# Gathering a group's expert rows into free weight columns and adding them by TensorE in the last block of a two-layer kernel

**Profiler page.** How to read it: one execution, slowest core, us unless ns; L and a number is a source line. 1 busy time by engine, 2 the same in 40 slices (tenths; PEclk the granted TensorE clock), 3 DMA queues, 4 the chain that set the end, 5 groups by cost and what they waited for, 6 DMA issues and landing times. The chain is left out here.

```text
span 1043.2 us, 16740 instructions
## 1 busy us (share of the span) xinstructions
PE 872.7 (84%) x4904; PEld 482.6 (46%) x4904; DVE 825.7 (79%) x1878; ACT 675.0 (65%) x1474; POOL 414.6 (40%) x350
## 2 busy tenths in 40 slices
PE   3899999999689999999999999859897985888502
PEld 1677777775312222222222222236666874876401
DVE  5666667778779898887888898349869979987896
ACT  4787778875257777776777787847253876766220
POOL 4488787777350000000000000000277740877885
PEclk9799999999869999998999999969998998989755
DMA  4555543172162424242323330000012441543223
GB/s 153 117 117 117 115 102 84 43 159 82 32 200 67 104 60 91 61 87 66 71 59 74 68 68 2 2 19 1 11 51 80 125 115 47 115 91 73 34 27 99
DMA packets 98386, 80.57 MB, mean 77 GB/s; under 512 B 9650, under 2 KB 94720, under 8 KB 98048
## 3 DMA queue, kind: packets, MB, share of 16 engines
q1 hardware_dynamic: 87040, 71.17, 28.0%
q0 software_dynamic: 11264, 8.43, 4.6%
HBM read 46.13 MB, written 32.85 MB: 76 GB/s over the span
## 5 line engine op out<-in xcount | busy, mean ns | idle before, releaser
L938 DVE TENSOR_REDUCE mx<-banks 128x1 f32<-128x512 f32 x480 | 300.4, 683 | 45.2 <-PE banks L1058 44.0
L1017 ACT ACTIVATE probs<-banks 128x512 f32<-128x512 f32 x512 | 268.6, 601 | 99.2 <-PE banks L1058 98.1
L1058 PE MATMUL banks<-qs,ks 74*128 74x512 bf16 x512 | 160.2, 393 | 4.8 <-ACT probs L1017 4.6
L1458 POOL DMA_INDIRECT x_all<-ys,index x64 | 118.9, 1858 | 65.5 <-DMA ys<-yg 42.5
L566 ACT ACTIVATE w<-banks,C 128x128 f32<-128x128 f32 x384 | 109.6, 373 | 50.5 <-PE banks L646 46.3
L1058 PE MATMUL banks<-probs,vw 128*32 128x512 f32 x1024 | 139.6, 618 | 0.1
L908 POOL COPY vw<-v_all 128x512 f32<-128x512 f32 (+1 forms) x8 | 4.9, 611 | 273.0 <-PE banks L1058 273.0
L1058 PEld LDWEIGHTS banks<-qs,ks 74*128 74x128 bf16 x512 | 35.9, 97 | 156.4 <-ACT probs L1017 111.7
L1443 POOL DMA_INDIRECT xs<-rows,index x64 | 74.6, 1166 | 82.8 <-DVE gate_hi L1572 64.0
L334 POOL TENSOR_TENSOR w<-w 128x512 f32<-128x512 f32 x64 | 81.9, 1280 | 53.8 <-ACT w L566 45.1
L1973 PE MATMUL banks<-w,hid 128*128 (+1 forms) x616 | 81.1, 288 | 23.7 <-ACT hid L1846 23.6
(11 more groups left out here) (240 smaller groups left out, 1654.9 us busy)
## 6 DMA issues: line engine op xcount, KB each, us to landing
ks<-qk_parts SPq DMA_DIRECT2D x48, 192.0 KB
qs<-qk_parts SPq DMA_DIRECT2D x144, 64.0 KB
leading<-lead SPq DMA_DIRECT2D x64, 128.0 KB, 2.4
lead<-leading SPq DMA_DIRECT2D x32, 256.0 KB, 2.9
qk_parts<-lead SPq DMA_DIRECT2D x48, 128.0 KB, 2.4
xs<-zrow SPq DMA_DIRECT2D x10, 580.5 KB, 7.9
xg<-xs SPq DMA_DIRECT2D x22, 258.0 KB, 3.3
ys<-yg SPq DMA_DIRECT2D x22, 256.0 KB, 2.4
```

The lines of the kernel that those rows point to most:

```text
L938: v.tensor_reduce(mx[:, o, at:at + 1], s_bank[slot(S_RING, par, o, u)], AX.X, ALU.max).then_inc(s_free, 1)
L1017: act.activation(probs[:, s % 2, j, :], e_bank[slot(E_RING, par, o, s * QUAD + j)], ACT.Exp, scale=SCALE).then_inc(exp_done, 1)
L1058: return nc.tensor.matmul(out, lhsT, rhs, start=start, stop=stop)
L1458: pool.indirect_dma_start(x_all[:, i * P:(i + 1) * P], None, ys[h][:, :], bass.IndirectOffsetOnAxis(index[:, h, c, k:k + 1], 0), compute_o ...
```

**Old kernel.**

| | before |
|---|---|
| three runs | 1042.1, 1044.71, 1045.55 us |
| median | 1044.71 us |
| profiled execution, its own time | 1044.94 us |
| its span in the trace | 1043.2 us |
| busy, PE / DVE / ACT / POOL | 872.7 / 825.7 / 675.0 / 414.6 us |
| chain that ended last, by line | PE L1973 11%, POOL L1458 5%, POOL L1443 3% |
| L1458, indirect gathers that add | 64, mean 1858 ns, 118.9 us busy |

**Task.**

```python
xn = _layernorm(x, axis=-1)
x = x + _L1_attn_ref(xn, ...) + _L1_ffn_ref(xn, ...)

# _L1_attn_ref: attention of 16 heads (8 wide) over axis 0 (8 positions), for each of 512 columns,
#   with a position term added to the logits; then out @ Wo + bo
# _L1_ffn_ref: 14 routed experts, each token takes the best 2, and 2 shared experts
top_v, top_i = jax.lax.top_k(gates, TOP_K)
masked = jnp.zeros_like(gates).at[jnp.arange(N)[:, None], top_i].set(top_v)
masked = masked / (masked.sum(axis=-1, keepdims=True) + EPS)
routed = jax.vmap(lambda rw_, W1_, W2_: _ffn(xf, rw_, W1_, W2_))(rms_w, w1, w2)
routed_out = jnp.einsum('end,ne->nd', routed, masked)
shared = jax.vmap(lambda rw_, W1_, W2_: _ffn(xf, rw_, W1_, W2_))(rms_w_s, w1_s, w2_s).sum(0)
return (routed_out + shared).reshape(B, T, D)
```

**Change tried.** For the last eight tiles (group 3), the 16 indirect gathers no longer add onto `x_all`: they write plainly into the first 1,024 columns of `w1` and `w2`, which held experts 0 to 3, no longer read by then. TensorE adds them, as products with the identity, into two PSUM banks that take group 3's attention projection as well, so that `add_attention` adds all of it in one. The gathers' order becomes: 8 plain (group 3, first rows), 8 adding (group 2, first rows), 8 plain (group 3, second rows), 8 adding (group 2, second rows). `join(0)` and `join(1)` stand ahead of the last four value products; `join(2)` stands between the two last additions.

```diff
+    y_parts = [w[:, 0:NB * P] for w in (w1, w2)]
+    last_bank = [banks[:, 0, :], banks[:, 1, :]]
...
             def gather(h):
 
-                pool.wait_ge(shared_added, HB if h == 0 else LATE // NSH)
                 for k in range(RY):
                     pool.wait_ge(y_stored[k], 16 * len(range(k, (h + 1) * GROUPS, RY)))
+                pool.wait_ge(shared_added, HB if h == 0 else LATE // NSH)
+                adding = range(HTILE if h == 0 else NB)
                 for c in range(2):
+                    if h == 1:
+                        for k in range(NB):
+                            pool.indirect_dma_start(y_parts[c][:, k * P:(k + 1) * P], None, ys[h][:, :],
+                                                    bass.IndirectOffsetOnAxis(index[:, h, c, NB + k:NB + k + 1], 0)).then_inc(y_gathered, 16)
                     if c == 1:
-                        pool.wait_ge(gathered[h][0], 16 * HTILE)
-                    for k in range(HTILE):
-                        if h == 1 and c == 0 and k == HTILE // 2:
-                            pool.wait_ge(shared_added, NB)
+                        pool.wait_ge(gathered[h][0], 16 * len(adding))
+                    for k in adding:
                         i = token_tile(h * HTILE + k)
                         pool.indirect_dma_start(x_all[:, i * P:(i + 1) * P], None, ys[h][:, :], bass.IndirectOffsetOnAxis(index[:, h, c, k:k + 1], 0),
                                                 compute_op=ALU.add).then_inc(gathered[h][c], 16)
...
             def join(g):
 
                 v.wait_ge(kept, 2 * (g + 1))
-                v.wait_ge(gathered[g // 2][1], 16 * HTILE)
+                v.wait_ge(gathered[g // 2][1], 16 * (HTILE if g < 2 else NB))
...
             def add_attention(g, half):
...
-                v.tensor_tensor(x, misc[half].rearrange("p (s d) -> p s d", s=HB), x, ALU.add).then_inc(added, 1)
+                v.tensor_tensor(x, last_bank[half].rearrange("p (s d) -> p s d", s=HB), x, ALU.add).then_inc(added, 1)
...
                         add_shared(7)
+                    if not more:
+                        join(0)
+                        join(1)
                     values(g, 4, 8)
-                for g in range(NT - 1):
-                    join(g)
-                for half in range(2):
-                    add_attention(NT - 1, half)
+                add_attention(NT - 1, 0)
+                join(2)
+                add_attention(NT - 1, 1)
...
             def project_attention(g, half):
                 pe.wait_ge(ta_kept, 2 * g + half + 1)
+                to = misc[half] if g < NT - 1 else last_bank[half]
                 for t in range(NT):
-                    last = mm(misc[half][:, t * P:(t + 1) * P], aoT[:, half, t * P:(t + 1) * P], wo[:, :])
+                    last = mm(to[:, t * P:(t + 1) * P], aoT[:, half, t * P:(t + 1) * P], wo[:, :], start=(g < NT - 1),
+                              stop=(g < NT - 1 or t == NT - 1))
                 last.then_inc(wa_full, 1)
...
+            def routed_parts(half):
+                if half == 0:
+                    pe.wait_ge(hid_ready, NS)
+                    pe.wait_ge(y_gathered, 16 * 2 * NB)
+                for c in range(2):
+                    mm(last_bank[half], ident[:, :], y_parts[c][:, half * NTOK:(half + 1) * NTOK], start=(c == 0), stop=False)
...
-            for g in range(2, NT):
-                for half in range(2):
-                    attention_out(g, half)
+            for half in range(2):
+                attention_out(2, half)
+            for half in range(2):
+                routed_parts(half)
+            for half in range(2):
+                attention_out(3, half)
```

More of the change, by code:

```diff
@@ L1309, in second_layer @@
     gathered = [[sem(f"gathered{h}{c}") for c in range(2)] for h in range(2)]
+    y_gathered = sem("y_gathered")
     xg_loaded, y_stored = [sem(f"xg_loaded{k}") for k in range(RX)], [sem(f"y_stored{k}") for k in range(RY)]
@@ L1465, in _ @@
                 gather(h)
-            for h in range(2):
-                pool.wait_ge(gathered[h][1], 16 * HTILE)
+            pool.wait_ge(gathered[0][1], 16 * HTILE)
+            pool.wait_ge(gathered[1][1], 16 * NB)
+            pool.wait_ge(y_gathered, 16 * 2 * NB)
         @block.vector
```

**Forecast.** With the last gather out of the race, VectorE's path and the stores behind it were to bound the kernel, moving the end 2.6 us forward to a forecast of 1042.1 us, range 1040.3 to 1044.2.

**Effect.** Change in run time: -0.27%.

| | before | changed kernel |
|---|---|---|
| median | 1045.43 us (20 runs) | 1041.88 us (20 runs, 1037.86 to 1046.36) |
| ratio, 95% interval | | 0.9973 [0.9962, 0.9984] |
| profiled execution, its own time | 1044.94 us | 1041.36 us |
| its span | 1043.2 us | 1039.6 us |
| POOL busy | 414.6 us | 399.5 us |

The kernel became faster by 0.27%, with an interval that excludes no change (the two medians alone are 0.34% apart). The first fence is the chain of waits at the end of the changed kernel (start, length in us, what): the answer to the earlier trace rows.

The account below looks back on a forecast made before the run.

Parts of the forecast that it names:

- The gathers leave the race: GpSimd's gathers at the end: the last adding gather lands 10 to 20 us earlier than 1033.96 us.
- TensorE's waits: TensorE needs the plain gathers by about 1019 us; at worst they end near 1018, so it hardly waits.
- The end by VectorE's path: VectorE's end: last addition ends near 1035.5 instead of 1036.5 us, first stores near 1032.8 instead of 1036.0.
- the tail of the stores: Last four stores: they follow the last addition at 1035.6 us, where before they queued until 1038.2.
- The joins' place gives back part of what the gather freed: Two joins ahead of VectorE's last products push their end from 1028.5 to 1030.86 us; the kernel's end gains 2.6.
- slower, if a plain gather costs more than an adding one: GpSimd's plain gathers cost 0.5 us more, last lands 8 us later, time about 1052 us; chance of slower 0.05.

**Why the prediction was right, and where it was off.**

**The main cause.** The kernel gained because VectorE's third join, which the stores wait for, no longer waits for GpSimd's gathers. Before, that wait was 3.20 us; after, it is nil, and the first store comes 3.37 us earlier, counted from the same VectorE instruction (56.54 us instead of 59.91; the instruction is the second shared-expert addition of group 3, `add_shared(7)`, which lies ahead of the last block's joins and stores). Delaying the last adding gathers by 16 unread plain ones brought the wait back (7.76 us), put the first store 7.86 us later, and that kernel took 1052.1 us against the changed kernel's 1041.01 beside it. Moving the two joins alone, without touching the gathers, measured a ratio of 0.9987 [0.9965, 1.0009] to the kernel before: no clear gain.

**The number.** The forecast was 1042.1 us, 2.6 us under the 1044.71 us known then; 20 runs of each kernel gave medians of 1041.88 and 1045.43 us, and a ratio of 0.9973, which is 2.8 us. That 1042.1 and 1041.88 lie so close is partly luck, for the kernel's executions scatter over 8 us and the kernel before came out 0.7 us higher than in its first three runs.

**The gathers leave the race: right.** The prediction took an adding gather's price as the worst case for a plain one and the scatter's 0.96 us as its estimate, and had the last landing 10 to 20 us earlier. A plain gather took 0.96 us at the median and the last landing moved by about 19 us, from 1033.96 to about 1015 us. Of these 19 us only 3.2 could count: right behind the gather stood VectorE's products, which in the profile before ended 5.5 us ahead of the landing, with two joins (2.35 us) to fill part of the gap.

**TensorE's waits: right, with room.** The order on TensorE puts the wait for all plain gathers ahead of the last group's transposes. The prediction held them ready near 1018 us at worst, just before the transposes; in the changed kernel the products that add them began at 998.30 us and ended 14 us before the transposes (1018.94 us).

**The end by VectorE's path: right, with the tail of the stores mis-sized.** The prediction had the last addition end near 1035.5 us and the first store go out near 1032.8. Measured on the clock of the profile before (plus 0.38 us, by which the last block began earlier in the profile after) they are 1035.5 and 1032.6 us. The step that was off is the tail, from the fifth store to the end: the prediction took it over unchanged from the kernel before, as 5.0 us. Measured it is 5.4 us before (the fifth store starts at 1037.8 us, not at the 1038.2 that half of the 4.48 us of issue gives) and 4.5 us after. So this stretch gained 3.2 us (from `add_shared(7)` to the end, 67.15 to 63.93) where the prediction said 2.6. The rest of the 3.6 us between the two spans, 0.4 us, is that earlier begin, which the change did not make.

**"The joins' place gives back part of what the gather freed": hardly.** The prediction saw rightly that the two joins ahead of the products push the last projection and the last addition 2.35 us later. It let the last four stores pay for this: they were to start 2.6 us earlier than before, the first four 3.2 us. The first four pay nothing, for the third join, which they wait for, has the same sum of VectorE's work ahead of it in either order: with the joins put back behind the products the first store came after the same 56.54 us. The last four do start later, 2.9 us after the first store instead of 1.9, and 1.1 us of this is the store queue's wait for the last addition. But at the end only 0.1 to 0.2 us of it is left (63.93 and 63.98 us from `add_shared(7)` to the end, 63.80 with the joins put back). During the pause the DMA engines still had the first four stores to move, and after it the last four took 0.45 us each to issue and 2.5 us to land, where without a pause they took 0.64 and 3.0 us. Why an unbroken row of stores is issued more slowly from the fifth on was not tested.

**The rival "slower, if a plain gather costs more than an adding one": did not occur,** at 0.96 us against 1.86. That a late last landing goes to the end is shown by the kernel with 16 more plain gathers, at 1052.1 us; the 0.5 us per gather itself was not tried.

**What to carry to other kernels.**

When a step at the end waits for two chains, the most that can be gained from shortening one is how far it stood behind the other: here 19 us of the gather's chain were worth 3.2 us. A second step that feeds the same output queue can come late at little cost while the first transfers are still under way: here the queue waited 1.1 us for it, and the end moved by 0.1 to 0.2 us. So work is best ordered by what lets the first transfer start. Where executions scatter by some us ahead of the changed stretch, traces are compared from an event that lies at its entrance: the executions here differed by up to 6 us there, and two of the changed kernel, 3.15 us apart there, agreed to 0.01 us from there to the first store.

**What was not expected of the hardware.**

**An addition in the DMA makes its issue on GpSimd 1.6 to 1.7 times as long.** With the same index count and the same rows of 512 bytes, a plain gather of the changed kernel took 0.94 us at least and 0.96 at the median; its adding ones took 1.53 and 1.65. Landing took 2.4 us at least and 2.5 at the median against 3.2 and 3.4:

```profile
L1464 POOL DMA_INDIRECT x_all<-ys,index x48: 1532/1649/2545, 887.2 to 1011.2; - x48
...
DMA to landing us min/median/max: 3.2/3.4/5.8
```

The Trainium skill, "DMA: Bandwidth & Descriptors", section "Anatomy of one DMA — SWDGE (gpsimd) path", fits a DMA of this path by 2.0 us and its bytes at 436 GB/s. An estimate by that page for the 64 KB of one gather is 2.15 us; the plain ones (2.4 us at least) come near it, the adding ones (3.2 us at least) do not.

**A gather's issue waits out an instruction of VectorE that is already running.** In the timeline of the changed kernel one plain gather begins while VectorE has 0.76 us left of an operation on two SBUF tensors, and takes 1.58 us. The next begins with VectorE idle and takes 0.94, although such an operation starts at 991.25 us, in the middle of it:

```profile
988.47 1.23 DVE L1672 TENSOR_TENSOR hT_all<-sc,qkd_all 128x1024 f32<-128x1024 f32 x1
988.93 1.58 POOL L1458 DMA_INDIRECT w<-ys,index  x1 [0.30 <-issue]
...
990.81 0.94 POOL L1458 DMA_INDIRECT w<-ys,index  x1 [0.30 <-issue]
991.25 1.96 DVE L1686 TENSOR_TENSOR rows<-rows,qkd_all 128x896 f32<-128x896 f32 x2 [1.55 <-ACT rows L1876]
```

The adding gathers show the same: the one of 1006.58 us, begun beside no such operation, took 1.53 us, that of 1008.42, begun with 1.05 us left of the operation of 1008.24, took 2.44. So what was left when the gather began was added to it, to within 0.2 us in these rows, and what began later added nothing. The Trainium skill, "GPSIMD Engine Reference", section "Specifications", says that GpSimd shares its SBUF interfaces with VectorE and contends with instructions of two SBUF inputs, and the trace agrees for those already running when the gather begins. VectorE's own durations did not change (the value products take 1.2 us in all traces).

**After one and the same wait TensorE's clock differs between executions.** Ahead of `add_shared(7)` TensorE waits 3.28 us for ScalarE in every one of three traces compared, and then runs the same 16 products at different speed. The fences show the stretch from 950 to 962 us (its length, then the busy time and count of PE, its weight loads, VectorE, ScalarE and GpSimd, then the granted clock, the DMA share and GB/s) and the first products after that wait, of the changed kernel run once more, of its first profile, and of the kernel with the joins' move alone:

```profile
950.00:962.00 12.00, 9.93 (x50) 6.49 (x51) 11.83 (x11) 6.08 (x11) 9.49 (x7) 1.00 0.35 61
```

```profile
950.71 2.02 PE L1982 MATMUL banks<-w,hid 128*128 x16 [3.28 <-ACT hid L1855]
```

```profile
950.00:962.00 12.00, 9.49 (x31) 5.86 (x32) 11.48 (x10) 6.08 (x12) 9.22 (x6) 0.72 0.35 62
```

```profile
951.35 2.58 PE L1982 MATMUL banks<-w,hid 128*128 x16 [3.28 <-ACT hid L1855]
```

```profile
950.00:962.00 12.00, 7.56 (x26) 5.83 (x26) 9.46 (x9) 6.70 (x11) 6.17 (x4) 0.59 0.39 77
```

```profile
953.38 3.75 PE L1975 MATMUL banks<-w,hid 128*128 x16 [3.28 <-ACT hid L1848]
```

From the start of these products to `add_shared(7)` it took 21.8 us at 1.00 (all of the stretch at 2.4 GHz), 24.3 us at 0.72 (part of it at 1.2 GHz) and 25.3 us at 0.59. Two more traces fit: the changed kernel with the joins put back took 21.8 us at 1.00, that with 16 more gathers 24.3 us at 0.72. So the clock goes with 3.5 of the 6.2 us by which `add_shared(7)` came at different times (972.52 to 978.71 us); the other 2.7 were there before the wait. Whether this makes the wider spread of the changed kernel's times (1034.8 to 1050.0 us in 12 runs, against 1041.5 to 1051.2 in 35 of the kernel before) was not tested and stays open.
